# Mask, query norm and row maximum in one VectorE operation per head, written to SBUF

**Trace summary.** The page is one execution under the profiler, slowest core; times in us unless marked ns, Lnnn a source line. Parts: engine busy times, 40 slices in busy tenths (PEclk is TensorE's granted clock), DMA queues, the critical chain, the costliest instruction groups (busy, mean ns, idle before and its releaser), DMA issues.

```text
span 327.3 us, 5444 instructions; the slowest of 8 cores (321.2 to 327.3 us)
## 1 busy us (share of the span) xinstructions
PE 280.9 (86%) x1944; PEld 226.4 (69%) x1944; DVE 211.3 (65%) x544; ACT 154.6 (47%) x359; POOL 164.4 (50%) x156
## 2 busy tenths in 40 slices
PE   0884779895989999979996899989898989997995
PEld 0552655475766767667984899766776767886995
DVE  2248763786567768688486655565858588677571
ACT  1467330234655657466833252383838384932220
POOL 2227710249085857764035248458594947024540
PEclk9998765587999999999999799999999999998999
DMA  6999300000000000005001000340000000000101
GB/s 158 212 323 314 130 0 0 0 1 3 0 1 2 10 0 10 0 9 194 11 11 61 2 0 2 100 157 2 1 10 0 10 1 10 0 11 8 34 0 49
DMA packets 9778, 15.12 MB, mean 46 GB/s; under 512 B 1470, under 2 KB 8267, under 8 KB 9752
## 3 DMA queue, kind: packets, MB, share of 16 engines
q1 hardware_dynamic: 9464, 14.62, 14.5%
q0 software_dynamic: 288, 0.16, 0.4%
HBM read 13.63 MB, written 0.66 MB: 44 GB/s over the span
## 4 chain that ended last, share of the span: by engine, by line
PE 45%; DVE 20%; issue 12%; ACT 10%; POOL 8%; DMA 3%; SPq 1%; POOLq 0%; ACTq 0%; DVEq 0%
PE ps L1052 10%; ACT probs L688 6%; PE ps L979 5%; PE ps L925 5%; POOL rn L471 4%; PE ps L908 4%; PE ps L997 4%; PE ps L870 4%; DMA xq<-x_seq 3%; DVE rowmax L1371 3%; PE ps L1062 2%; PE ps L875 2%; DVE negmax L1375 2%; PE ps L964 2%; PE ps L954 2%
## 5 line engine op out<-in xcount | busy, mean ns | idle before, releaser
L688 ACT ACTIVATE probs<-ps,negmax,rn 128x256 f32<-128x256 f32 x80 | 44.2, 572 | 25.6 <-DVE negmax L1375 25.6
L471 POOL TENSOR_TENSOR rn<-ssum,minus_half 128x8 f32<-128x8 f32 x21 | 35.6, 1697 | 34.4 <-DVE ssum L1316 34.2
L908 PE MATMUL ps<-attn_hi_sb,xT 128*128 128x512 f32 x128 | 47.3, 420 | 3.3 <-DVE onorm L1397 3.3
L540 POOL TENSOR_TENSOR hidl<-hid,hidh 114x256 fp32r<-114x256 f32 (+3 forms) x24 | 21.2, 883 | 48.9 <-DVE hidh L1472 48.9
L1371 DVE TENSOR_REDUCE rowmax<-ps 128x2 f32<-128x512 f32 x40 | 27.3, 684 | 22.0 <-PE ps L954 22.0
L908 PEld LDWEIGHTS ps<-attn_hi_sb,xT 128*128 128x128 f32 x128 | 24.8, 194 | 12.8 <-DVE onorm L1397 5.9
L1052 PE MATMUL ps<-hnTh,w_hi 128*114 128x256 f32 (+3 forms) x96 | 31.3, 326 | 2.0 <-DVE hnTl L1459 2.0
L1052 PE MATMUL ps<-hnTh,w_lo 128*114 128x256 f32 (+3 forms) x96 | 30.2, 315 | 0.0
L1052 PE MATMUL ps<-hnTl,w_hi 128*114 128x256 f32 (+3 forms) x96 | 30.1, 314 | 0.0
L737 ACT ACTIVATE gel<-ps,cols 114x256 f32<-114x256 f32 (+3 forms) x24 | 12.7, 528 | 34.2 <-PE ps L1052 29.5
L925 PE MATMUL ps<-ident,rot 128*128 128x128 f32 x168 | 22.1, 286 | 6.5 <-ACT sq L665 5.4
(11 more groups left out here) (162 smaller groups left out, 707.4 us busy)
## 6 DMA issues: line engine op xcount, KB each, us to landing
attn_w<-wqkv SPq DMA_DIRECT2D x2, 1536.0 KB, 14.7
w_flat<-w SPq DMA_DIRECT2D x2, 1364.0 KB
w_in<-w SPq DMA_DIRECT2D x2, 570.0 KB
xq<-x_seq SPq DMA_DIRECT2D x2, 512.0 KB, 7.7
attn_w<-wo SPq DMA_DIRECT2D x2, 512.0 KB, 9.2
rows<-rows SPq DMA_DIRECT2D x1, 769.0 KB
xw<-xw SPq DMA_DIRECT2D x1, 768.0 KB, 9.6
state<-x_own SPq DMA_DIRECT2D x1, 768.0 KB, 17.4
```

The source lines that it names most:

```text
L471: pool.tensor_tensor(rn[:, t % 2, c], ssum[:, c], minus_half[:, 0:H], ALU.pow).then_inc(inverted, 1)
L540: pool.tensor_tensor(hidl[0:MW[m], m, 0:width], hid[0:MW[m], m, 0:width], f32(hidh[0:MW[m], m, 0:width]), ALU.subtract).then_inc(hid_lo, 1)
L688: act.activation(probs[:, a, i, :], ps[2 * a + i // 2][:, (i % 2) * D:(i % 2 + 1) * D], ACT.Exp, scale=rn[:, t % 2, H + h:H + h + 1], bias ...
L908: mm = pe.matmul(bank[:, :], xT[:, a, c, at:at + P], wqkv_s[b][:, c, i * INNER:(i + 1) * INNER], start=(c == n == 0), stop=(c == DC - 1 an ...
```

**Starting point.**

| | before |
|---|---|
| median of 3 runs | 330.73 us (326.98 to 342.23) |
| profiled execution, its own time | 329.13 us |
| its span on the slowest core, and on all cores | 327.3 us, 321.2 to 327.3 us |
| PE busy | 280.9 us (86%) |
| DVE busy | 211.3 us (65%) |
| ACT busy | 154.6 us (47%) |
| POOL busy | 164.4 us (50%) |
| chain that ended last | PE 45%, DVE 20%, issue 12%, ACT 10%, POOL 8%, DMA 3% |

**Reference program.**

```python
q = l2norm(q) * qs
k = l2norm(k) * ksc
q, k = rotary_xpos(q, k)
...
bq = q.reshape(b, h, w, WINDOW, d) * QK_SCALE
sim = jnp.einsum('bhwid,bhwjd->bhwij', bq, bk)
mask = (i < j) | (i > j + WINDOW) | (j == -1)
sim = jnp.where(mask, -jnp.finfo(sim.dtype).max, sim)
attn = jax.nn.softmax(sim, axis=-1)
out = jnp.einsum('bhwij,bhwjd->bhwid', attn, bv)
```

**Modification.** Two mask matmuls for each group of 4 heads go. The mask, negated once on ScalarE, is added by VectorE: one `tensor_tensor_reduce` per head reads the scores from PSUM and the mask from SBUF, adds them, multiplies by the inverse norm, writes the product to `probs` in SBUF, and takes the minimum along the row. The scores come out negated, because the position tables of the queries are multiplied by -1 when they are scaled. The exponentials read and write `probs` in place with a constant scale of -1. The transposes of the probabilities wait for the minimum of both heads of a bank and the exponentials of one head. The buffers `identb`, `negmax` and `rowmax`, their load and the semaphore `bias_ready` are gone.

```diff
@@ -173,8 +172,7 @@
         khat = sb("khat", [P, INNER])
         rot = sb("rot", [P, 2, 2, INNER])
         qS = sb("qS", [P, 2, HP, P], F32R)
-        negmax = sb("negmax", [P, 2, H])
-        rowmax = sb("rowmax", [P, 2, H])
+        minus_max = sb("minus_max", [P, 2, H])
         lsum = sb("lsum", [P, 2, H])
         linv = sb("linv", [P, H])
         linv_wide = sb("linv_wide", [P, INNER], over="spare")
...
@@ -355,6 +353,15 @@
 
         def value_slot(l, t):
             return t if l == 0 else max(t - 1, 0)
+
+
+        def head_of(a, i):
+
+            return 4 * a + 2 * (i % 2) + i // 2
+
+        def score_of(a, i):
+
+            return ps[2 * a + i // 2][:, i % 2 * D:(i % 2 + 1) * D]
 
 
         @block.sync
@@ -420,7 +427,6 @@
         @block.gpsimd
         def _(pool):
             pool.dma_start(mask_sb[:, :, :, :], masks_in).then_inc(d_small, 16)
-            pool.dma_start(identb[:, :], ident_in).then_inc(d_small, 16)
             pool.memset(f32(xT[:, 0, 1, 0:1]), 0.0)
             pool.memset(f32(xT[:, 1, 1, 0:1]), 0.0).then_inc(column_zeroed, 1)
             pool.memset(minus_half[:, :], -0.5).then_inc(consts_set, 1)
@@ -621,6 +627,8 @@
 
             x_in(0)
             x_in(1)
+            act.wait_ge(d_small, 16)
+            act.activation(mask_sb[:, :, :, :], mask_sb[:, :, :, :], ACT.Copy, scale=-1.0).then_inc(mask_ready, 1)
             act.wait_ge(d_rows, 32)
             act.activation(tanh_g[:, :], row("gates", 2), ACT.Tanh).then_inc(tanh_done, 1)
             for k in range(2):
@@ -681,13 +689,11 @@
 
             def exps(l, t, a):
                 n = q_before(l, t)
-                act.wait_ge(pT_ps, 2 * n)
                 for i in range(4):
-                    h = 4 * a + 2 * (i % 2) + i // 2
-                    act.wait_ge(bias_ready, 4 * n + 2 * a + i // 2 + 1)
-                    act.activation(probs[:, a, i, :], ps[2 * a + i // 2][:, (i % 2) * D:(i % 2 + 1) * D], ACT.Exp,
-                                   scale=rn[:, t % 2, H + h:H + h + 1], bias=negmax[:, t % 2, h:h + 1],
-                                   accum_out=lsum[:, t % 2, h:h + 1]).then_inc(exped, 1)
+                    h = head_of(a, i)
+                    act.wait_ge(maxed, 8 * n + 4 * a + i + 1)
+                    act.activation(probs[:, a, i, :], probs[:, a, i, :], ACT.Exp, scale=-1.0,
+                                   bias=minus_max[:, t % 2, h:h + 1], accum_out=lsum[:, t % 2, h:h + 1]).then_inc(exped, 1)
 
             def copy_pT(l, t, a):
                 n = q_before(l, t)
@@ -889,7 +895,6 @@
             transposes_att()
             dense()
 
-            pe.wait_ge(d_small, 32)
             def transpose_h(l, t, after, count):
 
                 pe.wait_ge(x_ready, inputs_ready(l, t))
@@ -939,9 +944,6 @@
 
                 n = q_before(l, t)
                 pe.wait_ge((pTA_ready, pTB_ready)[a], n)
-                mask = mask_sb[:, min(t - 1, 1):min(t - 1, 1) + 1, :, :].rearrange("p x b k -> p x (b k)")
-                for i in range(2):
-                    pe.matmul(ps[2 * a + i][:, :], identb[:, :], mask.to_broadcast((P, 2, D)), start=True, stop=False)
                 if a == 0:
                     pe.wait_ge(q_hi, n + 1)
                     pe.wait_ge(q_lo, n + 1)
@@ -951,14 +953,16 @@
                     for part, (b, keys) in enumerate(((0, kH), (1, kH), (0, kL))):
                         for i in range(2):
                             own = slice(HD * i, HD * i + HD)
-                            mm = pe.matmul(ps[2 * a + i][:, j * D:(j + 1) * D], qS[own, b, 2 * a + j, :],
-                                           keys[own, 2 * a + j, t - 1:t + 1, :], start=False, stop=(j == 1 and part == 2))
+                            mm = pe.matmul(score_of(a, 2 * i + j), qS[own, b, 2 * a + j, :],
+                                           keys[own, 2 * a + j, t - 1:t + 1, :], start=(part == 0), stop=(part == 2))
                             if j == 1 and part == 2:
                                 mm.then_inc(scored, 1)
 
             def transpose_p(l, t, a):
+                n = q_before(l, t)
                 for i in range(4):
-                    pe.wait_ge(exped, 8 * q_before(l, t) + 4 * a + 2 * (i // 2) + 2)
+                    pe.wait_ge(maxed, 8 * n + 4 * a + 2 * (i // 2) + 2)
+                    pe.wait_ge(exped, 8 * n + 4 * a + i + 1)
                     for b in range(2):
                         c = (2 * (i % 2) + b) * P
                         mm = pe.transpose(ps[2 * a + i // 2][:, c:c + P], probs[:, a, i, b * P:(b + 1) * P], ident[:, :])
@@ -1270,8 +1274,9 @@
                 for i in range(2):
                     scale = row("qk_scale", HD, (l * 2 + i) * HD).unsqueeze(1)
                     for a in range(2):
-                        ins = dve.tensor_tensor(tab[:, l, :, i, a, :], tab[:, 0, :, i, a, :],
-                                                scale.to_broadcast((P, T, HD)), ALU.mult)
+                        ins = dve.scalar_tensor_tensor(out=tab[:, l, :, i, a, :], in0=tab[:, 0, :, i, a, :],
+                                                       scalar=(-1.0, 1.0)[i], in1=scale.to_broadcast((P, T, HD)),
+                                                       op0=ALU.mult, op1=ALU.mult)
                 ins.then_inc(tab_ready, 1)
 
             x_stats(0)
@@ -1365,15 +1370,15 @@
             def row_max(l, t, a):
 
                 n = q_before(l, t)
-                for i in range(2):
-                    heads = slice(4 * a + i, 4 * a + i + 3, 2)
-                    dve.wait_ge(scored, 4 * n + 2 * a + i + 1)
-                    dve.tensor_reduce(rowmax[:, t % 2, heads], ps[2 * a + i][:, :].rearrange("p (j k) -> p j k", j=2),
-                                      AX.X, ALU.max, negate=True).then_inc(maxed, 1)
-                    dve.wait_ge(maxed, 4 * n + 2 * a + i + 1)
-                    dve.wait_ge(q_inverted, n + 1)
-                    dve.tensor_tensor(negmax[:, t % 2, heads], rowmax[:, t % 2, heads],
-                                      rn[:, t % 2, H + heads.start:H + heads.stop:2], ALU.mult).then_inc(bias_ready, 1)
+                dve.wait_ge(q_inverted, n + 1)
+                dve.wait_ge(mask_ready, 1)
+                mask = mask_sb[:, min(t - 1, 1), :, :].rearrange("p b k -> p (b k)")
+                for i in range(4):
+                    h = head_of(a, i)
+                    dve.wait_ge(scored, 4 * n + 2 * a + i // 2 + 1)
+                    dve.tensor_tensor_reduce(out=probs[:, a, i, :], in0=score_of(a, i), in1=mask,
+                                             scale=rn[:, t % 2, H + h:H + h + 1], scalar=-MASKED, op0=ALU.add, op1=ALU.min,
+                                             accum_out=minus_max[:, t % 2, h:h + 1]).then_inc(maxed, 1)
 
             def add_to_state(l, t):
                 dve.wait_ge(wo_done, q_before(l, t) + 1)
```

More of the change, by code:

```diff
@@ L129, in program @@
         ident = sb("ident", [P, P])
-        identb = sb("identb", [P, P], BF16)
         rows = sb("rows", [P, ROW_W])
@@ L268, in program @@
             "q_prod khat_ready k_prod qT_ps kT_ps q_hi q_lo k_hi k_lo")
-        scored, maxed, bias_ready, exped, pT_ps, pTA_ready, pTB_ready, pv_done = sems(
-            "scored maxed bias_ready exped pT_ps pTA_ready pTB_ready pv_done")
+        mask_ready, scored, maxed, exped, pT_ps, pTA_ready, pTB_ready, pv_done = sems(
+            "mask_ready scored maxed exped pT_ps pTA_ready pTB_ready pv_done")
         linv_ready, linv_wide_ready, linv_spread, o_copied, on_ready, oT_ready, oTlo_ready, wo_done, x_attn = sems(
```

**Outcome.** Change in run time: -4.2%.

The changed kernel takes 314.07 us (median of 4 runs, 312.46 to 316.17) against 331.34 (326.98 to 342.23) for the kernel before. Their ratio is 0.958, with a 95% interval of 0.951 to 0.965: 4.2% faster. The ratio leaves disturbed runs out, so it is nearer to 1 than that of the two medians. The profiled executions have spans of 307.2 to 309.7 us on the eight cores, against 321.2 to 327.3 before; the medians of the eight are 309.0 and 323.1, 14.1 us apart.

What follows compares the result with a forecast made beforehand. The prediction took each attention step as one chain through all engines, lengthened by a bias held by GpSimd. Step gains of 10 to 14 us, cut to 9.5 for feed-forward waits, from about 329 gave 319.5 us, range 313 to 328.

Steps and rivals of the forecast that it cites:

- The reading of the long bias: In the attention step, the two-column first bias (1.47 us, both inputs in SBUF) is held back until GpSimd's weight split ends.
- The first exponential comes 2.1 us earlier: In attention steps where GpSimd splits weights alongside, 6 of 10: 0.43 + 0.69 + 1.47 - 0.45 = 2.1 us earlier.
- The price of the fused operation: On VectorE, the new operation reading PSUM costs 0.42 to 0.48 us per head, 0.4 to 0.45 issued back to back.
- The gain per step: Attention: 1.3 to 1.8 us for each of 6 steps, 0.5 to 0.8 for the other 4, together 10 to 14.
- the discount: Some of the 10 to 14 us is lost to the feed-forward's unmoved waits for GpSimd, so 9.5 is taken.
- the base of 329: The time of the kernel before, about 329 us, from which the gain of 9.5 us is taken.
- The exponentials then become the slower stage: In the attention step, exponentials at 0.57 us each with about the same work become slower than the new VectorE operation.
- The other side: Fused operation takes 0.8 us or more per head, every step waits for VectorE, about 338 us; slower by over 2%: 0.11.

**Why the prediction was right, and where it was too small.**

The main cause of the measured outcome is a wait between two engines, not work: the kernel before had it, the changed one does not. In 6 of the 10 attention steps an operation on two columns, the first bias (the negated row maxima times the inverse norm), took 1.2 to 1.5 us in place of 0.16, because both of its inputs lay in SBUF and GpSimd was splitting weights there. On all eight cores it ended within 0.03 us of the split's end; this is called the hold. With the row maxima alone moved to PSUM, all the work kept, the steps of tiles 2 and 3 fell from 17.0 to 15.8 us and the kernel took 321.75 us instead of 327.58 (ratio 0.981). With the mask matmuls left out as well it took 317.76 (ratio 0.970), and the steps of tiles 2 and 3 took 15.35, against 15.45 in the changed kernel. So the hold gives 6.6 us and the mask matmuls 2.6 more, 9.2 of the 9.7 us by which the steps of tiles 1 to 4 got shorter. The fused operation (one per head: scores plus mask, times the inverse norm, and the minimum) matters because it needs no such bias, not because it takes VectorE less time.

The Trainium skill, "SBUF — State Buffer", section "Who interferes with whom", says that a VectorE instruction with two SBUF inputs contends with a GpSimd instruction that reads SBUF, and that one with at most one SBUF input, outside the two-port modes, does not. The traces agree on both sides: 1.46 us with the row maximum in SBUF, 0.16 us with it in PSUM, both during a split of 1.66 us.

The steps of the prediction, one by one:

- The reading of the long bias, that GpSimd's split holds it: right, by two experiments. Putting such an operation back into the changed kernel brought holds of 1.25 and 1.52 us, ending with the split, and 332.10 us.
- The first exponential comes 2.1 us earlier where there is a hold: right. In tile 3 it started 0.53 us after VectorE's first operation in place of 2.28, and the 0.43 us of the mask matmuls ahead of that went too, together 2.18.
- The price of the fused operation, 0.42 to 0.48 us, 0.40 to 0.45 back to back: measured 0.48 and 0.40. Per four heads it takes 1.6 us, what two row maxima and two biases took without a hold (4 x 0.79 = 3.2 per step before, 8 x 0.40 = 3.2 after). The Trainium skill, "VectorE: DVE Perf Modes", section "Two Vector instructions with no wait between them", counts an operation that also writes out its accumulator as two instructions. The trace shows both, 480 and 82 ns, the second hidden under the next operation.
- The gain per step, 1.3 to 1.8 us with a hold and 0.5 to 0.8 without, 10 to 14 in all: measured 1.5 in tiles 2 and 3, 1.0 in tile 4, which was counted too high, 0.85 in tile 1, just above what was counted, and 0.7 in tile 5, together 11.1 us.
- The step that failed is the discount: "some is lost to the feed-forward's own waits for GpSimd, which do not move", by which 10 to 14 became 9.5. Nothing was lost there. From the first row maximum of tile 5 to that of the next layer's tile 1 the kernel before took 56.7 to 58.2 us on its eight cores, the changed one 55.5 to 55.6. So the time of 319.5 was 5.4 us too long. About 1.6 us of that are the discount against the 11.1 measured in the steps; 1.2 is the base of 329, where 314.07 / 0.958 makes 327.8; and the other 2.6 lie outside the steps, in stretches where TensorE's granted clock varied (0.50 against 0.94 for 10 us between two cores of the kernel before), which no term of the sum held.
- "The exponentials then become the slower stage": wrong, and without cost. They fell from 572 to 498 ns, which was not foreseen, and start 0.49 to 0.50 us apart, but VectorE also has the normalisation of the tile before between its two groups of four. It is the other way round: in the kernel before the chain of tile 3 ran through the exponentials (chain, core 5; start us, us, what):

```profile
119.65 0.76 ACT probs L688 x3
120.41 0.24 issue
120.66 1.15 ACT probs L688 x4
```

After, VectorE goes in tile 3 without a pause from its first fused operation (110.20) to the sum of squares for the next keys (114.04 to 114.76), and GpSimd's inverse norm waits for that. The chain of tile 4 runs through VectorE's eight fused operations too (before, through its row maxima), then through the statistics for the feed-forward and GpSimd:

```profile
124.57 0.95 PE ps L956 x12
...
125.65 0.48 DVE probs L1379
...
127.35 0.60 DVE onorm L1402
127.95 0.40 DVE probs L1379
128.36 0.40 DVE probs L1379
128.76 0.40 DVE probs L1379
129.17 0.40 DVE probs L1379
...
131.76 1.75 POOL rn L477
```

- The other side, a fused operation of 0.8 us or more, did not come: the longest of 80 took 0.485. Its price, about 338 us, was not added up from its own numbers: 6 steps of 1.9 us and 4 of 3.2 more on VectorE's queue are 24 us, less what the chain gains elsewhere.

Against the kernel before without hold and mask, the changed kernel is still 0.5 us faster in tile 1 and 0.7 in tile 5. In tile 1 the trace shows it: without hold and mask VectorE waited 0.50 us for ScalarE's squares, which stood behind four exponentials; in the changed kernel the exponentials start after one head and take 498 ns in place of 572, and that wait is gone. What stays open is tile 5. There the chain ran through ScalarE's eight exponentials in a row, so that shorter ones which start after one head and not two would do it; that is argued and was not tried. And of the 3 us outside the steps no run shows how much the change gave and how much the clock.

One line of the page misleads. It gives GpSimd 21% of the chain after, and in tiles 2 and 3 the chain runs through the weight splits. But the timeline shows the inverse norm behind them waiting for VectorE's sum, 2.35 us after the last split had ended:

```profile
115.01 1.74 POOL L477 TENSOR_TENSOR rn<-ssum,minus_half 128x8 f32<-128x8 f32 x1 [2.35 <-DVE ssum L1321]
```

**What to carry to other kernels.**

When an operation on a few columns takes many times its usual time, compare its end with the ends of the other engines' operations before thinking of its size: the shortest and the longest of one line beside each other (160 and 1464 ns here) point to it. If GpSimd works beside VectorE, give each small VectorE operation on the chain one input in PSUM, or fold it into one that reads PSUM. Moving the row maxima to PSUM gave 6.6 us, two thirds of the 9.7 that the whole rewrite gave in the steps of tiles 1 to 4. And what work taken off the chain ahead of a held operation gives need not be its own length: with 0.43 us of mask matmuls left out, steps in which the hold moved to the second, shorter-held bias got 0.8 us shorter, and where the same bias was still held, the hold took 0.45 us more and ate it.

**What was not expected of the hardware.**

- Exponentials of 128x256 took 498 ns with input in SBUF and a constant scale, 572 ns with input in PSUM and a scale by partition; which of the two differences does it was not tried.
- The hold lasted to the end of the one GpSimd instruction that the operation met. A bias that started 0.13 us before a split's end ended in the gap behind it (96.76 to 96.84 us) after 0.16 us and was not caught by the next split.
- A small operation that waits for the accumulator of the one before it costs 0.20 us on VectorE's queue (0.60 us between starts in place of 0.40), though it shows as 0.16.
